# A skip-window LSTM: where the state is returned to its layout, and in how many products

## The chip, the core and the metric

The kernel runs on one core of a Trainium2 chip. The metric is the device time of one execution in microseconds (us). Five engines work side by side, each in its own program order, and wait for one another through semaphores: TensorE (PE, with its weight loads PEld), VectorE (DVE), ScalarE (ACT), GpSimd (POOL) and the queue of SyncE (SP), which issues the DMAs.

## The reference

Four residual layers over x of shape (128, 128, 128): two graph layers with norms, a spectral layer and, last, the one that this change touches:

```python
h = relu(einsum('ts,bsh->bth', adj, x @ Wg0 + bg0))
h = relu(einsum('ts,bsh->bth', adj, h @ Wg1 + bg1))
for p in range(1, 5):                          # MAX_SKIP = 4
    nw = T // p
    wins = h[:, :nw * p, :].reshape(B * nw, p, H)
    last = lstm_last(Wih[p-1], Whh[p-1], bih[p-1], bhh[p-1], wins)   # p steps, last h
    h = h.at[:, arange(nw) * p + p - 1, :].set(last)
return x + h
```

For each skip p the sequence is cut into windows of p positions, an LSTM with zero start runs over the p positions of all windows at once, and its last hidden state replaces the last position of each window. Skip p + 1 reads what skip p has written.

## The kernel before

The last part of the program, `lstms`, takes the 128 batches in 8 turns of 16, and each turn in two lanes of 8 batches. For a lane the state is a tile of 128 hidden units (partitions) by 1024 columns, ordered position by position with the 8 batches inside (`p (t b)`). It is held as an upper and a lower part in float32r, `Xhi` and `Xlo`, so that a product of full precision is three fast ones (hi·hi, hi·lo, lo·hi). The tiles of `Xhi` and `Xlo` exist twice, for even and odd turns. `big` holds the input states of all turns as plain float32; turn i's piece is `states(i, l)`.

A turn has K = 11 steps: k = 0, 1 are skip 1 (half of the positions each, 512 columns), k = 2, 3 skip 2 (512 columns), k = 4 to 6 skip 3 (336) and k = 7 to 10 skip 4 (256). In each step come lane 0 and then lane 1; below, (k, l) is step k of lane l. For a unit (k, l):

- TensorE (`of_window`) multiplies the states with the input weights (L1575, 9 matmuls in a window's first step, 12 later) and, from the second step of a window on, the hidden state `Yhi`, `Ylo` with the recurrent weights (L1605, L1608, another 12). It waits until ScalarE has read the lane's gates of the step before (`acts_ready`), ahead of L1605 for `hidden` and ahead of L1608 for `hidden_lo`. The first step of skips 2 to 4 waits at its very start for `hidden` of the step before.
- ScalarE reads the gates out of PSUM (L1646: i, g, f, o) and takes tanh of the cell (L1692; L1670 in skip 1).
- VectorE makes the cell (`cell`: L1724, L1726, L1727, or L1729 in a first step) and, after waiting for the tanh, the hidden state (`outer`): the upper part (L1745), the same product once more in full (`full`, L1748) and their difference, the lower part (L1750). In a window's last step L1745 and L1750 write into `Xhi` and `Xlo`; in the others into `Yhi` and `Ylo`. In steps 0 and 1 the cell of the next unit stands between L1745 and L1748.

Two jobs of neighbouring turns lie in between. For the next turn, ScalarE's `upper` (L1653) and VectorE's `lower` (L1708) make `Xhi` and `Xlo` of a lane out of `big`; they stand in step `PREPARE` = 3. For the turn before, `returned(i - 1, half, lane)` brings the finished states back from hidden-major to position-major: TensorE multiplies `Xhi` and then `Xlo`, 128 strided columns of one batch at a time, with an identity (L1622, 4 batches, 8 matmuls of 128 columns), into the PSUM bank of the lane's f gate, and VectorE adds the bank to the residual in `xr` (L1717, semaphore `res`); then the queue stores `xr` to `out`. There are four returns in a turn (two halves of two lanes), after the units (0, 1), (1, 0), (1, 1) and (2, 0), on TensorE and on VectorE alike. After the last turn four more stand alone. The order of every engine's work is written out by hand in these loops.

## Time and profile before

| | |
|---|---|
| median of 3 runs | 2308.68 us (2308.61 to 2313.93) |
| the profiled execution's own time | 2307.04 us |
| its span | 2305.3 us |
| `lstms` in it | from 1664 us to the end |
| one turn (PE, start of step 0 to the next one's) | 78.3 us |
| PE, DVE, ACT busy in the span | 80%, 76%, 52% |
| granted TensorE clock, mean | 0.813 of full |

The span counts from the first to the last recorded instruction of the profiled execution. Times of rows are microseconds from the start of the span. A busy share is an average over stages; what ends last in one stage is read from the waits of that stage.

### The profile page before, as it was taken

Reading aid. Unit: us, or ns where it says so; the run is one execution under the profiler, and the core shown is the slowest. Engines: PE = TensorE matmul, PEld = TensorE weight load, DVE = VectorE, ACT = ScalarE, POOL = GpSimd, SP = SyncE. Lnnn points to the kernel's source line nnn. Section 1 sums busy time; section 2 is a strip of 40 time slices with the busy share of each in tenths; the row PEclk is TensorE's granted clock in tenths of the full one; section 3 lists DMA queues with packets and bytes.
Section 4 is the critical chain, followed back from the end, with each engine's and each line's share of the span. In section 5 each row is a group of like instructions: output and inputs, shape, how many; then the busy total and the mean of one; then the engine's idle time right before and its main releaser. Section 6 shows DMA issues by size and latency. Waiting matters only on the chain. (4 is left out here: it accounts for less than half of the span.)

```text
span 2305.3 us, 35751 instructions
## 1 busy us (share of the span) xinstructions
PE 1837.3 (80%) x9135; PEld 1428.0 (62%) x9135; DVE 1742.1 (76%) x7369; ACT 1208.3 (52%) x2947; POOL 116.7 (5%) x335
## 2 busy tenths in 40 slices
PE   3688899888439960499936999999589998999998
PEld 3566676666314320355625777777478887898887
DVE  5899999999889888766756655665377777777776
ACT  0255555555226760377623555555366666666665
POOL 0001110110000000000002111110000000000000
PEclk6555555555559985699978999999789999999998
DMA  4100000000000000000000000000201001101100
GB/s 125 42 1 0 0 0 0 0 0 0 1 1 1 1 1 0 1 2 3 3 11 10 19 27 18 18 18 27 83 1 37 10 28 37 37 1 37 37 19 19
DMA packets 29404, 38.99 MB, mean 17 GB/s; under 512 B 2749, under 2 KB 21886, under 8 KB 28030
## 3 DMA queue, kind: packets, MB, share of 16 engines
q1 hardware_dynamic: 29310, 37.88, 5.0%
q8 instruction: 42, 0.69, 0.1%
q14 instruction: 52, 0.43, 0.1%
HBM read 20.57 MB, written 17.30 MB: 16 GB/s over the span
## 5 line engine op out<-in xcount | busy, mean ns | idle before, releaser
L1646 ACT ACTIVATE ls_g<-ls_gates,ls_lbias 128x256 f32<-128x256 f32 (+2 forms) x624 | 304.0, 563 | 111.9 <-PE ls_gates L1608 57.5
L1575 PE MATMUL ls_gates<-ls_Xhi,ls_Wih_hi 128*128 128x256 f32 (+2 forms) x624 | 215.7, 357 | 65.0 <-DVE ls_Xhi L1745 45.8
L1575 PE MATMUL ls_gates<-ls_Xhi,ls_Wih_lo 128*128 128x256 f32 (+2 forms) x624 | 211.9, 352 | 0.0
L1575 PEld LDWEIGHTS ls_gates<-ls_Xhi,ls_Wih_hi 128*128 128x128 f32 x624 | 128.3, 206 | 78.8 <-DVE ls_Xhi L1745 50.2
L644 ACT ACTIVATE eig_mu<-eig_pS,tiny 128x1 f32<-128x1 f32 x126 | 32.9, 261 | 245.2 <-PE eig_pS L714 240.4
L1575 PE MATMUL ls_gates<-ls_Xlo,ls_Wih_hi 128*128 128x256 f32 (+2 forms) x624 | 142.9, 347 | 0.2
L721 PE MATMUL eig_pP<-IAQ,eig_u 128*128 128x128 f32 x252 | 95.7, 480 | 49.3 <-DVE eig_u L492 47.4
L1397 ACT ACTIVATE g_lane<-g_B 128x512 f32<-128x512 f32 x128 | 74.3, 593 | 115.7 <-PE g_B L1472 64.0
L1575 PEld LDWEIGHTS ls_gates<-ls_Xhi,ls_Wih_lo 128*128 128x128 f32 x624 | 128.3, 206 | 8.6
L1692 ACT ACTIVATE ls_g<-ls_c 128x512 f32<-128x512 f32 (+2 forms) x144 | 70.2, 487 | 115.7 <-DVEq L1731 115.7
L686 PE MATMUL eig_pD<-big,L_W 128*128 (+1 forms) x256 | 123.9, 586 | 2.5 <-ACT eig_pD L612 2.4
L721 PEld LDWEIGHTS eig_pP<-IAQ,eig_u 128*128 128x128 f32 x252 | 60.0, 296 | 105.2 <-DVE eig_u L492 105.2
L714 PEld LDWEIGHTS eig_pS<-eig_c,ones 128*128 128x128 f32 x252 | 60.0, 296 | 93.1 <-DVE eig_c L424 81.0
L1575 PEld LDWEIGHTS ls_gates<-ls_Xlo,ls_Wih_hi 128*128 128x128 f32 x624 | 108.4, 202 | 13.7 <-DVE ls_Xlo L1750 2.2
L1091 ACT ACTIVATE g_lane<-x,g_ln_ba,g_ln_ra 128x128 f32 (+1 forms) x256 | 101.8, 481 | 25.2 <-DVE g_ln_ba L1100 25.2
L1605 PE MATMUL ls_gates<-ls_Yhi,ls_Whh_hi 128*128 128x256 f32 (+2 forms) x384 | 112.6, 312 | 0.0
L1605 PE MATMUL ls_gates<-ls_Yhi,ls_Whh_lo 128*128 128x256 f32 (+2 forms) x384 | 112.4, 312 | 0.0
L714 PE MATMUL eig_pS<-eig_c,ones 128*128 128x3 f32 x252 | 70.9, 351 | 42.9 <-DVE eig_c L424 31.4
L1324 DVE TENSOR_TENSOR x<-x,g_B 128x512 f32 (+1 forms) x64 | 44.0, 688 | 79.4 <-PE g_B L1447 65.6
L725 PE MATMUL eig_pQ<-IAQ,eig_u 128*128 128x128 f32 x252 | 93.9, 474 | 0.0
L716 PE MATMUL eig_pX<-IAQ,eig_xm 128*128 128x128 f32 x252 | 92.7, 469 | 0.0
L825 DVE SCALAR_TENSOR_TENSOR eig_prod<-eig_shifts,eig_d,eig_R 128x64 f32<-128x64 f32 x384 | 91.7, 282 | 0.8
(467 smaller groups left out, 5039.7 us busy)
## 6 DMA issues: line engine op xcount, KB each, us to landing
rest<-x SPq DMA_DIRECT2D x16, 512.0 KB, 2.6
ls_xr<-rest SPq DMA_DIRECT2D x8, 1024.0 KB, 4.8
out<-ls_xr SPq DMA_DIRECT2D x16, 512.0 KB, 3.2
raw_Wih<-in_Wih SPq DMA_DIRECT2D x1, 1024.0 KB, 4.9
raw_Whh<-in_Whh SPq DMA_DIRECT2D x1, 1024.0 KB, 6.8
scratch<-g_lane SPq DMA_DIRECT2D x32, 16.0 KB
g_lane<-scratch SPq DMA_DIRECT2D x1, 512.0 KB, 3.8
L_W<-in_L_W SPq DMA_DIRECT2D x2, 128.0 KB
```

The lines of the kernel that those rows point to most:

```text
L686: last = nc.tensor.matmul(pD[j][:, half * 2 * P:(half + 1) * 2 * P], T["L0_W1"][:, j * P:(j + 1) * P], big[:, bass.ds(of_pair(k, l) + half ...
L714: nc.tensor.matmul(pS[:, 0:3], ones[:, :], c3[:, :], start=True, stop=True).then_inc(sums_ready, 1)
L716: nc.tensor.matmul(pX[:, 0:P], xm[:, :].broadcast_to([P, P]), ident, start=True, stop=True).then_inc(xrow_ready, 1)
L721: nc.tensor.matmul(pP[:, 0:P], u[:, :].broadcast_to([P, P]), A, start=True, stop=True).then_inc(prow_ready, 1)
L725: nc.tensor.matmul(pQ[:, 0:P], u[:, :].broadcast_to([P, P]), Qt, start=True, stop=True).then_inc(qrow_ready, 1)
L825: link.mark(nc.vector.scalar_tensor_tensor(prod[:, k, :], x[:, :], d[:, row:row + 1], Rs[:, t + 1, k, :], ALU.subtract, ALU.mult))
L1091: last = nc.scalar.activation(h[lane][:, b * P:(b + 1) * P], x[:, bass.ds(of_pair(k, lane) + b * P, P)], ACT.Relu, bias=N["b"][:, r:r + 1] ...
L1397: nc.scalar.activation(dst(l), banks[l][:, bank, :], func, bias=bias).then_inc(S[kept], 1)
L1575: return nc.tensor.matmul(G[l][:, q, 0:n].rearrange("p (w b) -> p w b", b=LB), Wx[w][:, w0 + q * P:w0 + (q + 1) * P], view(X(i, l, part), ...
L1605: nc.tensor.matmul(G[l][:, q, 0:n], Wh[w][:, w0 + q * P:w0 + (q + 1) * P], Y[l][0][:, 0:n], start=False, stop=False)
L1646: return nc.scalar.activation(g[l][GATE[q]][:, 0:n], G[l][:, GATE[q], 0:n], ACT.Tanh if q == "g" else ACT.Sigmoid, bias=bias[:, (skip - 1) ...
L1692: nc.scalar.activation(g[l][2][:, 0:n], c[l][:, 0:n], ACT.Tanh).then_inc(tanh_ready, 1)
```

## The change

Four things are altered, all in `lstms`.

1. The `full` product of a window's last step is written into `big` and no longer into the lane's third gate tile. It goes to `states(i, l)` read as `p (b t)`, so that each batch's 128 positions are contiguous there. VectorE still walks it position by position with the 8 batches innermost: neighbouring elements are 128 elements (512 bytes) apart. The following difference (`lo`) reads the same strided view.
2. A return multiplies that contiguous float32 copy with the float32 identity: 4 matmuls in place of 8, and the float32r identity `identr` is gone.
3. The returns are dealt over four steps. On TensorE they come after (0, 1), (2, 0), (4, 0) and (7, 0), on VectorE after (1, 0), (2, 0), (4, 0) and (7, 0). The f gate's matmuls of (3, 0) and (3, 1), (5, 0) and (8, 1) now wait for the add before them.
4. `upper` and `lower` for the next turn move from step 3 to steps 8 and 9: `upper` after lane 0's tanh, `lower` after lane 1's `outer`.

```diff
-    identr = sb("identr", [P, P], F32R)
-    PREPARE = 3
+    AFTER = {(0, 1): (0, 0), (2, 0): (0, 1), (4, 0): (1, 0), (7, 0): (1, 1)}
+    ADDED = {(1, 0): (0, 0), (2, 0): (0, 1), (4, 0): (1, 0), (7, 0): (1, 1)}
+    READER = {(3, l): (0, l) for l in range(LLANES)} | {(5, 0): (1, 0), (8, 1): (1, 1)}
...
-                    if k == PREPARE and q == GATE["f"] and i:
-
-                        p.wait_ge(res, part_of(i - 1, 1, l))
+                    if (k, l) in READER and q == GATE["f"] and i:
+
+                        p.wait_ge(res, part_of(i - 1, *READER[k, l]))
...
                 if half:
                     p.wait_ge(res, part_of(i, 0, l))
+                    if i < LTURNS - 1:
+                        p.wait_ge(acts_ready, num(i + 1, 3 if l == 0 else 6, l))
                 else:
                     p.wait_ge(hidden_lo, num(i, K - 1, l))
                 for b in range(LB // 2):
-                    for part in range(2):
-                        last = nc.tensor.matmul(G[l][:, GATE["f"], b * P:(b + 1) * P], X(i, l, part)[:, half * LB // 2 + b:W:LB], identr[:, :],
-                                                start=(part == 0), stop=(part == 1))
+                    first = (half * LB // 2 + b) * P
+                    last = nc.tensor.matmul(G[l][:, GATE["f"], b * P:(b + 1) * P], states(i, l)[:, first:first + P], ident, start=True, stop=True)
...
-                        if k == PREPARE and i < LTURNS - 1:
-                            upper(i + 1, l)
+                        if l == 0 and k in (8, 9) and i < LTURNS - 1:
+                            upper(i + 1, k - 8)
...
                 if s == skip - 1:
                     hi, lo = (view(X(i, l, part), skip, s, w1, nw) for part in range(2))
+                    first = w1 * skip + s
+                    full = states(i, l).rearrange("p (b t) -> p t b", b=LB)[:, first:first + (nw - 1) * skip + 1:skip, :]
...
-                        if i and k == 2 and l == 0:
-                            returned(i - 1, 1, 1)
-                        if k == PREPARE and i < LTURNS - 1:
-                            lower(i + 1, l)
+                        if i and (k, l) in ADDED:
+                            returned(i - 1, *ADDED[k, l])
+                        if l == 1 and k in (8, 9) and i < LTURNS - 1:
+                            lower(i + 1, k - 8)
```

How the instructions stand now. TensorE, at the start of the second turn, from the end of unit (0, 1) to the end of (1, 0); L1622 is the return, whose pair of rows stands four times, and the digits of a tile are its lane and, behind the underscore, its even or odd turn:

```order
L1575 MATMUL ls_gates1<-ls_Xlo1_1,ls_Wih_hi 128x512 x3
L1622 MATMUL ls_gates0<-ls_identr,ls_Xhi0_0 128x128
L1622 MATMUL ls_gates0<-ls_identr,ls_Xlo0_0 128x128
...
L1575 MATMUL ls_gates0<-ls_Xhi0_1,ls_Wih_hi 128x512
...
L1575 MATMUL ls_gates0<-ls_Xlo0_1,ls_Wih_hi 128x512 x3
L1622 MATMUL ls_gates1<-ls_identr,ls_Xhi1_0 128x128
```

The same place in the changed kernel, to the end of unit (1, 0) and the start of (1, 1); `IAQ` holds the float32 identity:

```order
L1576 MATMUL ls_gates1<-ls_Xlo1_1,ls_Wih_hi 128x512 x3
L1625 MATMUL ls_gates0<-IAQ,big 128x128 x4
L1576 MATMUL ls_gates0<-ls_Xhi0_1,ls_Wih_hi 128x512
...
L1576 MATMUL ls_gates0<-ls_Xlo0_1,ls_Wih_hi 128x512 x3
L1576 MATMUL ls_gates1<-ls_Xhi1_1,ls_Wih_hi 128x512
```

Four matmuls stand for eight, and no return follows (1, 0) any more. VectorE in the changed kernel, step 8 of a late turn: the end of (8, 1) and the start of (9, 0), and further down the same between (9, 1) and (10, 0); L1704 is `lower`:

```order
L1748 TENSOR_TENSOR ls_Ylo1<-ls_g1_1,ls_Yhi1 128x256
L1704 TENSOR_TENSOR ls_Xlo0_0<-big,ls_Xhi0_0 128x1024
L1720 TENSOR_TENSOR ls_g0_0<-ls_g0_0,ls_g2_0 128x256
L1722 TENSOR_TENSOR ls_c0<-ls_c0,ls_g1_0 128x256
...
L1748 TENSOR_TENSOR ls_Ylo1<-ls_g1_1,ls_Yhi1 128x256
L1704 TENSOR_TENSOR ls_Xlo1_0<-big,ls_Xhi1_0 128x1024
L1720 TENSOR_TENSOR ls_g0_0<-ls_g0_0,ls_g2_0 128x256
```

Before, steps 8 and 9 had nothing between the units, and the two `lower` (L1708) stood behind the units of step 3, as here behind (3, 0):

```order
L1745 TENSOR_TENSOR ls_Xhi0_1<-ls_g3_0,ls_g2_0 128x64x8
L1748 TENSOR_TENSOR ls_g1_0<-ls_g3_0,ls_g2_0 128x512
L1750 TENSOR_TENSOR ls_Xlo0_1<-ls_g1_0,ls_Xhi0_1 128x64x8
L1708 TENSOR_TENSOR ls_Xlo0_0<-big,ls_Xhi0_0 128x1024
L1724 TENSOR_TENSOR ls_g0_1<-ls_g0_1,ls_g2_1 128x512
L1726 TENSOR_TENSOR ls_c1<-ls_c1,ls_g1_1 128x512
```

So each `lower` now stands ahead of a cell of 256 columns, (9, 0) and (10, 0), where it stood ahead of one of 512 or 336.

## Rows read from the trace of the kernel before

**Rows 1.** The page: shares of the chain that ended last.

```profile
PE 20%; DVE 5%; ACT 2%; issue 0%; DVEq 0%
```

**Rows 2.** One turn: us, busy PE, PEld, DVE, ACT, POOL, granted clock, DMA.

```profile
1819.86:1898.17 78.31, 72.22 (x412) 66.16 (x411) 60.41 (x118) 49.98 (x104) 0.00 (x0) 0.96 0.08 28
```

**Rows 3.** Timeline of TensorE, a return between two units; start us, duration us.

```profile
1745.77 0.23 PE L1622 MATMUL ls_gates<-ls_identr,ls_Xhi 128*128 128x128 f32 x1
...
1747.51 0.45 PE L1575 MATMUL ls_gates<-ls_Xhi,ls_Wih_hi 128*128 128x512 f32 x1
```

**Rows 4.** Timeline of TensorE: full-precision 128x128 products of `layers`, two records each.

```profile
1440.90 1.95 PE L1447 MATMUL g_B<-U,g_lane 128*128 128x128 f32 x16
```

**Rows 5.** Timeline of TensorE in steps 1 to 3: return (1, 0), units (2, 0), (3, 0).

```profile
1832.65 0.45 PE L1622 MATMUL ls_gates<-ls_identr,ls_Xhi 128*128 128x128 f32 x1 [0.67 <-DVE ls_xr L1717]
...
1834.63 0.59 PE L1575 MATMUL ls_gates<-ls_Xhi,ls_Wih_hi 128*128 128x512 f32 x1
...
1840.06 0.44 PE L1575 MATMUL ls_gates<-ls_Xhi,ls_Wih_hi 128*128 128x512 f32 x1
...
1842.21 0.39 PE L1575 MATMUL ls_gates<-ls_Xhi,ls_Wih_hi 128*128 128x512 f32 x1
```

**Rows 6.** Timeline of VectorE in steps 3 and 4: lower, (3, 1), lower, (4, 0).

```profile
1853.55 1.22 DVE L1708 TENSOR_TENSOR ls_Xlo<-big,ls_Xhi 128x1024 fp32r<-128x1024 f32 x1
...
1859.39 1.22 DVE L1708 TENSOR_TENSOR ls_Xlo<-big,ls_Xhi 128x1024 fp32r<-128x1024 f32 x1
1860.53 0.50 DVE L1729 TENSOR_TENSOR ls_c<-ls_g 128x336 f32<-128x336 f32 x1
...
1863.03 0.50 DVE L1729 TENSOR_TENSOR ls_c<-ls_g 128x336 f32<-128x336 f32 x1
```

**Rows 7.** Timeline of TensorE: start of (4, 1), start of L1605 of (5, 0).

```profile
1858.20 0.42 PE L1575 MATMUL ls_gates<-ls_Xhi,ls_Wih_hi 128*128 128x336 f32 x1 [3.26 <-DVE ls_Xhi L1745]
...
1863.11 0.32 PE L1605 MATMUL ls_gates<-ls_Yhi,ls_Whh_hi 128*128 128x336 f32 x1
```

**Rows 8.** Timeline of VectorE: (9, 0), then the cells of (9, 1) and (10, 0).

```profile
1890.70 0.42 DVE L1724 TENSOR_TENSOR ls_g<-ls_g 128x256 f32<-128x256 f32 x1
1891.03 0.42 DVE L1726 TENSOR_TENSOR ls_c<-ls_c,ls_g 128x256 f32<-128x256 f32 x1
...
1892.45 0.42 DVE L1745 TENSOR_TENSOR ls_Yhi<-ls_g 128x256 fp32r<-128x256 f32 x1 [0.54 <-ACT ls_g L1692]
...
1893.59 0.42 DVE L1724 TENSOR_TENSOR ls_g<-ls_g 128x256 f32<-128x256 f32 x1
...
1896.48 0.42 DVE L1724 TENSOR_TENSOR ls_g<-ls_g 128x256 f32<-128x256 f32 x1
```

**Rows 9.** Timeline of ScalarE in steps 8 and 9: tanh (8, 0), gates and tanh (8, 1).

```profile
1886.22 0.42 ACT L1692 ACTIVATE ls_g<-ls_c 128x256 f32<-128x256 f32 x1 [0.64 <-DVEq L1731]
1886.82 1.57 ACT L1646 ACTIVATE ls_g<-ls_gates,ls_lbias 128x256 f32<-128x256 f32 x4 [0.18 <-PE ls_gates L1608]
```

**Rows 10.** Timeline of TensorE: L1605 of (10, 0), start of (10, 1), next turn's (0, 0).

```profile
1893.93 0.28 PE L1605 MATMUL ls_gates<-ls_Yhi,ls_Whh_hi 128*128 128x256 f32 x1
...
1895.32 0.28 PE L1575 MATMUL ls_gates<-ls_Xhi,ls_Wih_hi 128*128 128x256 f32 x1
...
1898.17 0.39 PE L1575 MATMUL ls_gates<-ls_Xhi,ls_Wih_hi 128*128 128x512 f32 x1
```

**Rows 11.** Groups by line and form, whole span: busy us, mean ns.

```profile
L1653 ACT ACTIVATE ls_Xhi<-big 128x1024 fp32r<-128x1024 f32 x16 | 16.6, 1042 | 15.4 <-PEq L1865 15.4
L1748 DVE TENSOR_TENSOR ls_g<-ls_g,ls_c 128x512 f32<-128x512 f32 x32 | 22.1, 690 | 3.5
L839 DVE TENSOR_REDUCE eig_resc<-eig_R 128x128 f32<-128x256 f32 x21 | 8.9, 425 | 2.2 <-DVE eig_R L829 0.3
L1435 ACT ACTIVATE big<-g_B 128x512 f32 x26 | 26.9, 1134 | 37.2 <-PE g_B L1447 37.2
L1397 ACT ACTIVATE g_lane<-g_B 128x512 f32<-128x512 f32 x128 | 74.3, 593 | 115.7 <-PE g_B L1472 64.0 <-PE g_B L1447 49.7 <-PE g_B L1494 1.9
```

More of the change, by code:

```diff
@@ L1532, in lstms @@
     K = len(plan)
-    PREPARE = 3
+    AFTER = {(0, 1): (0, 0), (2, 0): (0, 1), (4, 0): (1, 0), (7, 0): (1, 1)}
+    ADDED = {(1, 0): (0, 0), (2, 0): (0, 1), (4, 0): (1, 0), (7, 0): (1, 1)}
+    READER = {(3, l): (0, l) for l in range(LLANES)} | {(5, 0): (1, 0), (8, 1): (1, 1)}
     step = sem("p6_step"); in_ready = sem("p6_in"); gates_ready = sem("p6_gates"); acts_ready = sem("p6_acts")
     cell_ready = sem("p6_cell"); tanh_ready = sem("p6_tanh"); hidden = sem("p6_hidden"); back = sem("p6_back"); res = sem("p6_res"); stored = sem("p6_stored")
-    ig_made = sem("p6_ig_made"); ig_ready = sem("p6_ig"); f_ready = sem("p6_f"); hidden_lo = sem("p6_hidden_lo"); ident_ready = sem("p6_ident"); x_back = [sem(f"p6_x_back{t}") for t in range(2)]; cut = sem("p6_cut")
+    ig_made = sem("p6_ig_made"); ig_ready = sem("p6_ig"); f_ready = sem("p6_f"); hidden_lo = sem("p6_hidden_lo"); x_back = [sem(f"p6_x_back{t}") for t in range(2)]; cut = sem("p6_cut")
     GATE = {"i": 0, "f": 1, "g": 2, "o": 3}
     UNITS = [(k, l) for k in range(2) for l in range(LLANES)]
-    assert plan[PREPARE][:2] == (2, 1) and LTURNS % 2 == 0
+    assert all(plan[k][1] == 0 for k, _ in AFTER) and all(plan[k][1] == 1 for k, _ in READER)
     def view(t, skip, s, w1, nw):
@@ L1755, in turn @@
                     outer(i, k, l, (lambda: cell(i, *UNITS[u + 1])) if u + 1 < len(UNITS) else None)
-                    if i and u:
-                        half, lane = UNITS[u - 1]
-                        returned(i - 1, half, lane)
+                    if i and (k, l) in ADDED:
+                        returned(i - 1, *ADDED[k, l])
                 for k in range(2, K):
```

15 lines of the change are left out of this document (5 added, 10 removed).

## The prediction, made before the changed kernel was run

> **What bounds the kernel now.** I read the page's chain first: it names mostly TensorE, and no DMA [rows 1]. The window of one turn comes next: 78.3 us, VectorE busy 60.4 us of it, the granted clock 0.96 of full [rows 2]. 60 of 78 looks like room, so the third view is VectorE's timeline in steps 8 to 10, and it shows none: the unit (9, 0) runs L1724, L1726, L1727, then 0.54 us in which VectorE waits for ScalarE's tanh, then L1745, L1748, L1750, and the next unit's cell starts 2.89 us after this one's; so does the one after [rows 8]. TensorE's timeline has 2.85 us between (10, 1) and the next turn's (0, 0) [rows 10]. In a third of the turn the two are level: VectorE is idle there, but in order, behind its own tanh. What TensorE's timeline still shows of waits is 3.26 us ahead of (4, 1), for VectorE's hidden state, and 0.67 us ahead of the return (1, 0) [rows 5, 7]. So the reader is to see two bounds that take turns: TensorE's matmuls in most places, VectorE's in-order chain close behind. A change that takes work from TensorE and gives it to VectorE has to be followed along VectorE's chain.
>
> **What TensorE saves.** Eight matmuls of a return push the next unit back by 1747.51 - 1745.77 = 1.74 us [rows 3]. The nearest row for the new one is a full-precision 128x128 product with contiguous weights: 16 records, two to a product, take 1.95 us with the last one's own duration in it, at most 0.12 each [rows 4]; four products take 8 x 0.12 = 0.95 us. That is 0.8 us a return, 28 returns within turns: 22 us if TensorE were the bound everywhere. The unit (2, 0), behind three returns and the 0.67 us wait, takes 1840.06 - 1834.63 = 5.43 us together with the return behind it, so 3.7 without it, where the like unit (2, 1) takes 2.15 us [rows 5]. That is half the clock for nearly all of it, and another 1.5 us a turn could come back. I follow the time from the end of one turn on.
>
> **End of a turn (upper and lower in steps 8 and 9).** `upper` (1.04 us [rows 11]) now starts when tanh (8, 0) ends, at 1886.64; the gates of (8, 1), which began at 1886.82, begin at about 1887.7 [rows 9]. VectorE was a little behind them, so its cell of (8, 1) is 0.7 us late. `lower` adds 1.14 us (start to next start [rows 6]): the cell of (9, 0) is 1.85 us late and its L1745 ends at 1892.45 + 1.85 + 0.42 = 1894.7. L1605 of (10, 0) wanted that at 1893.93 [rows 8, 10]: TensorE waits 0.8 us. The second `upper` starts behind tanh (9, 0), at 1894.3, and the gates of (9, 1), which then start at 1895.3, are read by about 1896.9; (10, 1) started at 1895.32 [rows 10] and needs that bank. The next turn's (0, 0) is 1.6 us late. VectorE is worse off: cell (9, 1) has to wait for gate g at 1896.1 (2.5 us late), the second `lower` makes cell (10, 0) 3.7 us late. The gates of (10, 1) are queued on ScalarE behind tanh (10, 0), so they are read at 1903.5, and (0, 1) of the next turn, which needs them and could start at 1901.9, waits 1.6 us more.
>
> **Start of the next turn.** VectorE comes to cell (0, 0) two units of 2.89 us after cell (10, 0) at 1900.15, at 1905.9. With this cell, ScalarE's gate i of (0, 1) and the tanh, L1745 of (0, 0) is at 1907.4. From here four operations of 0.69 us make a unit [rows 11], 2.76 us, so L1745 of (1, 0) is at 1912.9 and (2, 0), which needs it, starts at 1913.7, 15.5 us into a turn counted from 1898.17. Before it is 1834.63 - 1819.86 = 14.8. All that fewer and shorter returns give ahead of (2, 0) is gone: with them TensorE alone would be there 2 us earlier. From (2, 0) to (3, 0) it was 1842.21 - 1834.63 = 7.6 us [rows 5]; now 2.1, 0.6 of wait for `hidden_lo`, 0.95 and 2.1, 5.7 us at full clock or 7.3 if the half-clock stretch stays. (3, 0) stands at 21.2 to 22.8 instead of 22.35: -1.1 to +0.5 us.
>
> **Middle.** With `lower` gone from step 3, (3, 1) ends 0.35 us sooner. But (5, 0) has a new wait: its f matmuls need the add of return (1, 0), which VectorE does after `outer` of (4, 0). The cell of (4, 0) can start at 1859.4 instead of 1860.53, `outer` ends 2.50 us later, the add takes 0.7 [rows 6, 11]: 1862.6. Eight matmuls of the states are still to come then (0.16 us each), so L1605 of (5, 0) starts at 1863.9, where it was 1863.11 [rows 7]: +0.8 us. The return (1, 0) itself lies in TensorE's wait ahead of (4, 1) and costs nothing; without that cover it would be 0.95 us. The waits at (3, l) and (8, 1) come long after their adds.
>
> Without anything for the strides, a turn changes by -0.3 to +1.3 us, seven turns by -2 to +9.
>
> **The strided write and read.** No row of before has VectorE writing at a step of 512 bytes. Below, it costs nothing: L839 reads 256 elements at just that step in 425 ns [rows 11], what 256 contiguous ones take (0.42 us [rows 8]). Above, the same tile `big`, written by ScalarE at a step of 32 bytes (L1435), takes 1134 ns where 512 contiguous columns take 593 (L1397) [rows 11]: 1.06 ns more per element, 0.5 us for 512, 0.25 for 256. A gain is excluded: the contiguous form is the fastest of these rows. I take each by its nearest row: the write at 1 ns per element, the read at nothing. On VectorE's chain ahead of (2, 0) stand the writes of (10, 0), (10, 1), (0, 0), (0, 1): 0.25 + 0.25 + 0.5 + 0.5 = 1.5 us; ahead of the add for (5, 0) that of (3, 1), 0.5 us. So +2.0 us a turn, +1.7 to +3.3 in all.
>
> The Trainium skill (SBUF — State Buffer, SBUF: two separate sides) says SBUF has 16-byte lines and that each access crossing to a new one pays a penalty, so that only up to 4 fp32 elements of stride are free. By that rule the read of L1750 would pay as well as the write. L839 goes against it for reads, L1435 agrees for writes.
>
> **Sum.** 2307.0 (the profiled execution's own time) + 7 x 2.5 = 17.5, + 1.5 for the first turn, which has no return but the same writes in steps 0 and 1, - 1 for the last four returns (each 0.8 shorter at full clock, three on the end's path, perhaps nothing at half clock) = 2325. The median of the runs is 1.6 us above the profiled execution: 2327 us.
>
> **Rivals.**
> 1. *Both strides free*: -2 to +9 us, 2305 to 2318. For it: L839. Chance 0.27.
> 2. *The read pays too*: the same four plus one units again, +2.0 us a turn, +14 and some on the first turn: 2333 to 2350. For it the rule above, against it L839, whose pairs alternate between only two places, where here eight follow one another. Chance 0.20.
> 3. *Faster: TensorE's work sets every turn.* The point that decides it is VectorE's lateness behind `lower`: L1745 of (9, 0) ended at 1892.87 and was wanted at 1893.93 [rows 8, 10], slack 1.06 us. If ScalarE and VectorE absorbed the moved work within it, 4 x 0.8 + 1.5 of clock + 0.35 at (4, 1) = 5.05 us a turn came back, 35 us: 2273. Against it: 1.04 + 1.14 us are put there twice into a chain that has no gap but the tanh's. Chance 0.10.
> 4. *The new product does not do what it says*: if four full-precision products took as long as the eight, 0.8 us more each, TensorE would lose only the part not hidden by its waits, at most 1.7 us a turn: inside my range.
>
> **How the numbers follow.** My forecast (write pays, read does not, 2317 to 2337) has 0.40, the rivals 0.27, 0.20 and 0.10, 0.03 is left for others. 2327 is its middle. 2305 to 2350 takes in the first two rivals and leaves out about 2 in 10. A measurement of this kernel tells about 0.3%, 7 us, from no change. Slower by more is nearly all of the forecast and of rival 2 and a part of rival 1: 0.68; within 0.3% most of rival 1: 0.20; faster 0.12.
>
> **What would show it.** Right (lines of the changed kernel): a return's matmuls push the next unit back by about 0.95 us; L1746, `full`, in a last step near 1.2 us for 512 columns, and L1748, `lo`, at 0.69; TensorE waits ahead of (0, 1), (2, 0), at f of (5, 0) and in step 10; a turn of 80 to 81.6 us. Wrong: L1746 at 0.69 (rival 1), L1748 at 1.2 (rival 2), a turn near 73 us with TensorE never waiting in steps 8 to 10 (rival 3). The least sure step is the half-clock stretch: more waits could bring more of it, 1.5 us each.

## The result, and the profile after

The changed kernel takes 2363.65 us (median of 4 runs, 2361.09 to 2366.79), the kernel before on the same chip 2311.3 (2308.61 to 2314.99): a ratio of 1.0226, 95% interval 1.0204 to 1.0248. The prediction was 2327 us, with a range of 2305 to 2350: slower was right, the size was not. The profiled execution took 2366.79 us, its span 2365.1. The two profiled executions differ by 59.8 us, of which 8.3 lie ahead of `lstms`: its first matmul is at 1672.75 us instead of 1664.45. The change does not touch that part, and the same start scatters from 1664.26 to 1673.84 us over the profiles of the versions below that leave it as it is. So turns are compared from their own starts. The kernel before took 2309 to 2315 us (medians) beside the groups of versions below, and each version is given with its ratio to the runs of before beside it.

The chain that ended last, from the page, against [rows 1]:

```profile
DVE 14%; PE 9%; ACT 5%; issue 1%; DVEq 0%
```

TensorE had 20% of it and has 9; VectorE went from 5 to 14. One turn, with the columns of [rows 2], and in the second line seven microseconds of it, most of them unit (2, 0) and the return behind it:

```profile
1924.88:2010.16 85.28, 73.13 (x412) 63.89 (x411) 66.44 (x119) 49.70 (x102) 0.00 (x0) 0.92 0.08 25
1939.00:1946.00 7.00, 5.14 (x13) 3.76 (x14) 6.75 (x10) 2.54 (x5) 0.00 (x0) 0.51 0.00 0
```

A turn is 85.3 us instead of 78.3; VectorE is busy 6.0 us longer in it, and the granted clock fell from 0.96 to 0.92. In the second line it is 0.51 of full: the lower of TensorE's two levels, called half clock below. The groups by line and form, which answer to [rows 11] (in the changed kernel L1746 is `full`, L1748 is `lo`; the last line is `lo` of the kernel before, L1750):

```profile
L1748 DVE TENSOR_TENSOR ls_Xlo<-big,ls_Xhi 128x512 fp32r<-128x512 f32 x48 | 50.9, 1061 | 1.6
L1746 DVE TENSOR_TENSOR big<-ls_g,ls_c 128x512 f32<-128x512 f32 x32 | 34.2, 1069 | 3.5
L1746 DVE TENSOR_TENSOR ls_g<-ls_g 128x512 f32<-128x512 f32 x16 | 10.9, 684 | 0.0
...
L1750 DVE TENSOR_TENSOR ls_Xlo<-ls_g,ls_Xhi 128x512 fp32r<-128x512 f32 x48 | 33.2, 692 | 1.6
```

The same instruction at the same line takes 684 ns into `ls_g` and 1069 into `big`: the write at a step of 512 bytes costs 0.38 us for 512 elements. The read back out of `big` costs nearly as much (1061 ns, 692 before). TensorE's timeline answers to [rows 3, 5, 7, 10]; the turn's (0, 0) is at 1924.88, L1625 is the return, and what ended a wait stands in brackets:

```profile
1919.89 0.39 PE L1606 MATMUL ls_gates<-ls_Yhi,ls_Whh_hi 128*128 128x256 f32 x1 [0.95 <-DVE ls_Yhi L1743]
...
1928.47 0.47 PE L1576 MATMUL ls_gates<-ls_Xhi,ls_Wih_hi 128*128 128x512 f32 x1 [1.33 <-ACT ls_g L1642]
...
1930.65 1.05 PE L1625 MATMUL ls_gates<-IAQ,big 128*128 128x128 f32 x8
...
1940.86 0.79 PE L1576 MATMUL ls_gates<-ls_Xhi,ls_Wih_hi 128*128 128x512 f32 x1 [4.22 <-DVE ls_Xhi L1743]
...
1948.56 0.39 PE L1576 MATMUL ls_gates<-ls_Xhi,ls_Wih_hi 128*128 128x512 f32 x1
...
1964.27 0.42 PE L1576 MATMUL ls_gates<-ls_Xhi,ls_Wih_hi 128*128 128x336 f32 x1 [1.81 <-DVE ls_Xhi L1743]
...
1969.43 0.65 PE L1576 MATMUL ls_gates<-ls_Xhi,ls_Wih_hi 128*128 128x336 f32 x1 [0.81 <-DVE ls_xr L1713]
...
1971.84 0.48 PE L1606 MATMUL ls_gates<-ls_Yhi,ls_Whh_hi 128*128 128x336 f32 x1
```

The return is down from 1.74 to 1.05 us, as meant. In front of (2, 0) TensorE now waits 4.22 us, and then runs the unit at half clock (0.79 and 0.63 us where a record of 512 columns at full clock is 0.39). VectorE in the same stretch is what it waits for:

```profile
1935.68 1.07 DVE L1748 TENSOR_TENSOR ls_Xlo<-big,ls_Xhi 128x512 fp32r<-128x512 f32 x1
1936.66 0.69 DVE L1743 TENSOR_TENSOR ls_Xhi<-ls_g,ls_c 128x512 fp32r<-128x512 f32 x1
1937.27 0.69 DVE L1725 TENSOR_TENSOR ls_c<-ls_g 128x512 f32<-128x512 f32 x1
1938.10 1.04 DVE L1746 TENSOR_TENSOR big<-ls_g,ls_c 128x512 f32<-128x512 f32 x1
1939.18 1.03 DVE L1748 TENSOR_TENSOR ls_Xlo<-big,ls_Xhi 128x512 fp32r<-128x512 f32 x1
1940.13 0.68 DVE L1743 TENSOR_TENSOR ls_Xhi<-ls_g,ls_c 128x512 fp32r<-128x512 f32 x1
```

From one L1743 to the next it is 3.5 us (1936.66, 1940.13), no gap between; the prediction had four operations of 0.69 us, 2.76. The moved work at the end of a turn answers to [rows 6, 8]: after `lower`, the cell of the next unit starts 4.1 us behind the last one's, where it was 2.89:

```profile
1913.60 0.42 DVE L1720 TENSOR_TENSOR ls_g<-ls_g 128x256 f32<-128x256 f32 x1 [0.46 <-ACT ls_g L1642]
...
1916.53 1.22 DVE L1704 TENSOR_TENSOR ls_Xlo<-big,ls_Xhi 128x1024 fp32r<-128x1024 f32 x1
1917.66 0.42 DVE L1720 TENSOR_TENSOR ls_g<-ls_g 128x256 f32<-128x256 f32 x1
```

### The profile page after: what moved, and what is told of

Its sections match the earlier page's. It is cut to its first block and busy times, and to the rows that moved or that the text cites. A ratio compares the mean times of both kernels' runs of the same rounds, so it can differ in the third digit from the quotient of the medians.

```text
span 2365.1 us, 35752 instructions
## 1 busy us (share of the span) xinstructions
PE 1851.5 (78%) x9124; PEld 1418.1 (60%) x9135; DVE 1789.8 (76%) x7368; ACT 1206.6 (51%) x2947; POOL 116.9 (5%) x335
## 5 line engine op out<-in xcount | busy, mean ns | idle before, releaser
L1576 PE MATMUL ls_gates<-ls_Xlo,ls_Wih_hi 128*128 128x256 f32 (+2 forms) x624 | 150.6, 361 | 13.3 <-DVE ls_Xlo L1748 13.1
L1606 PE MATMUL ls_gates<-ls_Yhi,ls_Whh_hi 128*128 128x256 f32 (+2 forms) x384 | 118.0, 326 | 6.2 <-DVE ls_Yhi L1743 6.2
L1606 PE MATMUL ls_gates<-ls_Yhi,ls_Whh_lo 128*128 128x256 f32 (+2 forms) x384 | 114.8, 318 | 0.0
```

The lines of the kernel that those rows point to most:

```text
L1576: return nc.tensor.matmul(G[l][:, q, 0:n].rearrange("p (w b) -> p w b", b=LB), Wx[w][:, w0 + q * P:w0 + (q + 1) * P], view(X(i, l, part), ...
L1606: nc.tensor.matmul(G[l][:, q, 0:n], Wh[w][:, w0 + q * P:w0 + (q + 1) * P], Y[l][0][:, 0:n], start=False, stop=False)
```

## The experiments

Starts of units are read from TensorE's timelines and counted from the (0, 0) of their turn.

### The change in two halves: places alone, format alone

`e1_place`: the order of the changed kernel, the return of before, `full` contiguous in `g`.

```diff
-                    full = states(i, l).rearrange("p (b t) -> p t b", b=LB)[:, first:first + (nw - 1) * skip + 1:skip, :]
...
-                    last = nc.tensor.matmul(..., states(i, l)[:, first:first + P], ident, start=True, stop=True)
+                    for part in range(2):
+                        last = nc.tensor.matmul(..., X(i, l, part)[:, half * LB // 2 + b:W:LB], identr[:, :], start=(part == 0), stop=(part == 1))
```

> Placement alone: the changed kernel's order of returns, of their readers and of the upper and lower halves of the next turn, but each return again eight products from X, and the full product again contiguous in g. Theory F (the two VectorE strides are the cause: 0.38, 0.27 and 0.18 us on each of two instructions per output row, 48 us of VectorE in the trace): the time comes back to within 8 us of before, 2303 to 2319, and a turn is under 79.5 us. Theory P (the places are the cause, above all the halves of the next turn cut in steps 8 and 9, and the returns of upper positions that now stand between later windows): it stays at 2345 or more, a turn at 83 or more. Theory S (each has a part, since the strides lengthen the steps in which the moved work stands): 2325 to 2345, a turn of 80 to 83.

`e2_format`: `before` with the opposite edit (strided `full` in `big`, four products), nothing moved.

> Format alone: the order of the kernel before, but each return is four full-precision products from the copy that VectorE writes into big, strides and all. Theory F: the loss stays, 2345 to 2370. Theory P: within 8 us of before or below it, since a return takes 1.0 us of TensorE in place of 1.74. Theory S: 2320 to 2345.

Measured: places alone 2338.97 us, ratio 1.0102 (1.0081 to 1.0122); format alone 2339.02, 1.0111 (1.0094 to 1.0129). Their product is 1.0214, the full change measured 1.0226: two parts of about equal size that simply add, and both inside what theory S expected. F and P each explain half. A turn is 81.6 and 81.9 us on average where before it is 78.5 (the changed kernel 85.3, k1 to k5 below from 75.9 to 84.1; all from the starts of (0, 0) in turns 1 to 7).

### Late halves alone given back

`e3_early`: `upper` and `lower` again in step 3.

```diff
-                if i > 1:
-                    a.wait_ge(back, part_of(i - 2, 1, l))
...
-                        if l == 0 and k in (8, 9) and i < LTURNS - 1:
-                            upper(i + 1, k - 8)
+                        if k == 3 and i < LTURNS - 1:
+                            upper(i + 1, l)
```

> The changed kernel with the upper and lower halves of the next turn cut in step 3 again (the wait of the upper half on the returns goes, as no return reads X any more). Theory F: no more than 8 us off the changed kernel, since the 2.1 us that the two lower halves take on VectorE only change their place: 2356 to 2372. Theory P, if the late halves are its main part: 2350 or less, with the last windows of a turn back at their spacing of before.

Measured: 2355.98 us, 1.0188 (1.017 to 1.0207). To move the late halves back gives about 8 us of the 52 when the rest of the change is there. The gaps at (0, 1) and in step 10 go, but TensorE's wait ahead of (4, 1) grows from 1.81 to 2.88 us and the one at f of (5, 0) from 0.81 to 1.90: `lower` is in VectorE's way in step 3 as well. A turn of this kernel also has more half clock (0.90 granted instead of 0.92), so the 8 us are not the price of the late halves alone.

### The strides alone

`e4_rows`: the changed kernel, `full` in the order of X, the step of eight elements moved to TensorE's weight load. `e5_rows_old` is the same in the order of before.

```diff
-                    full = states(i, l).rearrange("p (b t) -> p t b", b=LB)[:, first:first + (nw - 1) * skip + 1:skip, :]
+                    full = view(states(i, l), skip, s, w1, nw)
...
-                    ... states(i, l)[:, first:first + P], ident, ...
+                    ... states(i, l)[:, half * LB // 2 + b:W:LB], ident, ...
```

> The changed kernel without the VectorE strides: the full product goes into big in the order of X (runs of eight elements), lower half read from the same, and each return's four full-precision products take their stationary columns eight elements apart. Theory F: both instructions fall back to about 0.69, 0.51 and 0.42 us, VectorE gets its 48 us back, and the time falls to 2305 to 2330, unless the loads of strided fp32 columns cost a return as much as it gained (then near 2330). Theory P: 2350 or more.

> Order of the kernel before, four full-precision products with stationary columns eight elements apart from a copy that VectorE writes in the order of X: no VectorE stride, places as before. The columns by eight took 0.475 us a product in the first measurement (two passes), so a return is 1.9 us against 1.74 before: 2311 to 2320. If full-precision products cost more at these places than their time on TensorE: above 2325.

Measured: `e4_rows` 2333.94 us, 1.0089 (1.0071 to 1.0108); `e5_rows_old` 2307.33, 0.9987 (0.9973 to 1.0001). So at the dealt places the strides cost 1.0226 less 1.0089, 32 us, and at the old ones 1.0111 less 0.9987, 29 us: all the format's loss is the two strides. These are net figures, since the kernel without the strides also has the longer return (its weights now lie eight elements apart). What is left without them is the places' part, 1.0089, as with the old return (1.0102) within the intervals. And four full-precision products of strided columns are no worse than the eight float32r ones they replace.

### What a step costs

Two kernels that leave out the computation and run single instructions: 512 elements a partition at different steps (`m1_steps`), and the two instructions of the changed kernel in two orders (`m2_pairs`).

> Not the kernel: the reference's computation is left out, and single instructions are measured with operands at different steps (VectorE and ScalarE over 512 elements a partition; TensorE with moving and stationary operands). From the traces: VectorE at 0.6 to 0.7 us dense, and about 0.38 us more where its write or one of its reads steps 512 bytes; the read of pairs 128 elements apart no more than dense. If only elements that share 16 bytes are cheap, steps of 2 and 3 elements cost little or nothing and 4 and more the full price, for reads as for writes. If the price follows the bytes spanned, it grows with the step up to 16 elements and beyond. If a price is only paid on writes, the reads all take the dense time.

> Not the kernel: the reference's computation is left out, and VectorE's two instructions (the full product, and the lower half made from it) are measured alone, per skip, in the order in which the changed kernel runs through them (eight batches, 512 bytes apart, innermost) and in another order: two batches innermost, then the positions, then the four pairs of batches. In the first measurement a read of pairs 128 elements apart took 0.696 us against 0.692 dense, and eight 128 apart 1.031. If two open lines are kept apart for writes as for reads, the pair order takes 0.69 at skip 1; at skip 2, where each 16 bytes still hold two elements, 0.69 as well; at skips 3 and 4 (one or two elements in 16 bytes) 0.6 to 0.8 over 336 and 0.6 over 256. If pairs are free only for reads, the full product takes 1.03 at skip 1 and the lower half 0.69. GpSimd's copy across is measured beside them.

Groups by form in `m1_steps`, mean ns of one behind the comma, VectorE first: dense (L67), written at a step of 2, 3, 4 and 8 elements (L70, L73, L76, L79), read at 2 and 4 (L85, L91); eight places 512 bytes apart, written (L109), read (L115), both (L118) and both inputs read so (L121); two places 512 bytes apart (L129) and four (L131).

```profile
L67 DVE TENSOR_TENSOR S<-B,K 128x512 f32<-128x512 f32 x6 | 4.2, 692 | 0.2
L70 DVE TENSOR_TENSOR S<-B,K 128x512 f32<-128x512 f32 x6 | 4.2, 694 | 0.2
L73 DVE TENSOR_TENSOR S<-B,K 128x512 f32<-128x512 f32 x6 | 5.1, 846 | 0.2
L76 DVE TENSOR_TENSOR S<-B,K 128x512 f32<-128x512 f32 x6 | 6.4, 1070 | 0.2
L79 DVE TENSOR_TENSOR S<-B,K 128x512 f32<-128x512 f32 x6 | 6.8, 1135 | 0.2
L85 DVE TENSOR_TENSOR S<-B,K 128x512 f32<-128x512 f32 x6 | 4.2, 692 | 0.2
L91 DVE TENSOR_TENSOR S<-B,K 128x512 f32<-128x512 f32 x6 | 6.5, 1091 | 0.2
L109 DVE TENSOR_TENSOR S<-B,K 128x512 f32<-128x512 f32 x6 | 6.2, 1031 | 0.2
L115 DVE TENSOR_TENSOR S<-B,K 128x512 f32<-128x512 f32 x6 | 6.2, 1031 | 0.2
L118 DVE TENSOR_TENSOR S<-B,K 128x512 f32<-128x512 f32 x6 | 6.1, 1023 | 0.2
L121 DVE TENSOR_TENSOR S<-B,RC 128x512 f32<-128x512 f32 x6 | 7.5, 1249 | 0.2
L129 DVE TENSOR_TENSOR S<-B,K 128x512 f32<-128x512 f32 x6 | 4.2, 696 | 0.2
L131 DVE TENSOR_TENSOR S<-B,K 128x512 f32<-128x512 f32 x6 | 6.2, 1032 | 0.2
```

These lines show why L839 misled the prediction. L839 of the kernel reads pairs 128 elements apart; such a read costs nothing (696 against 692), and a read that goes round four places at the same step costs the full price (1032). The step was the same, the pattern was not. A strided read and a strided write in one instruction are paid once (1023). A write at a step of four elements pays 1070, one of eight 1135; the price does not grow with the step in that proportion. The Trainium skill (SBUF — State Buffer, SBUF: two separate sides) states that SBUF has 16-byte lines that need at least two hits each, and concludes that one can stride up to four fp32 elements for free; these rows agree with the two hits (a step of 2 free, of 3 dearer) and not with the four: a step of 4 already costs 1070 to 1091.

In `m2_pairs`, with two batches innermost (pair order), `full` at skip 1 (L67) pays in full and `lo` (L70) does not; in the changed kernel's order both pay (L73, L76).

```profile
L67 DVE TENSOR_TENSOR S<-B,K 128x512 f32<-128x512 f32 x6 | 6.3, 1057 | 0.2
L70 DVE TENSOR_TENSOR RD<-S,RC 128x512 fp32r<-128x512 f32 x6 | 4.2, 700 | 0.2
L73 DVE TENSOR_TENSOR S<-B,K 128x512 f32<-128x512 f32 x6 | 6.2, 1032 | 0.2
L76 DVE TENSOR_TENSOR RD<-S,RC 128x512 fp32r<-128x512 f32 x6 | 6.2, 1031 | 0.2
```

So alternating between two places is free for a read and not for a write.

### The read's half of the stride taken away

`v6_pairs` is `e2_format`, and `v6d_pairs_dealt` the changed kernel, with `full` and `lo` in pair order.

```diff
+                    o, tc = (t[:, 0:n].rearrange("p (w c b) -> p c w b", c=LB // 2, b=2) for t in tiles_[:2])
+                    hi, lo = (X(i, l, part).rearrange("p (t c b) -> p c t b", c=LB // 2, b=2)[:, :, every, :] for part in range(2))
+                    full = states(i, l).rearrange("p (c b t) -> p c t b", c=LB // 2, b=2)[:, :, every, :]
```

> The format alone (order of the kernel before, four full-precision products from big, which took 2339 us) with the full product and the lower half run through in pairs of batches. Theory F (in this kernel the format costs by the strides alone): if pairs are free at skips 1 and 2, 36 to 40 of the 48 us of VectorE come back and the time is 2314 or less, and below before as far as the return's 0.7 us of TensorE counts: 2290 to 2314. Theory R (the four full-precision products in these places cost by themselves): above 2320.

> The changed kernel with the same pair order. The strides cost about 26 us at the places of before and 30 at the dealt ones (the kernel without them took 2334), so most of that comes back: 2330 to 2342, and 20 to 28 us more than its counterpart at the places of before, which is then the price of the places once more, now with short returns. Theory F, that the places are free once windows are short: within 8 us of it.

Measured: 2340.01 us, 1.0111 (1.0085 to 1.0136), and 2353.23, 1.0181 (1.0159 to 1.0204). Theory F missed for the first, since it had hoped for the write as well, and the second lies above its 2330 to 2342 us for the same reason. The first time lies where theory R had it, but R's reason does not hold, as the four products cost no time at these places in `e5_rows_old`. The read's part came back on VectorE (`lo` 750 ns in place of 1070 for 512, 13.5 us of its busy time). The time of the first did not move; the changed kernel gained 10 us, and its average turn went from 85.3 to 84.2 us. A turn of `e2_format` and one of `v6_pairs`, columns as above:

```profile
1918.39:2000.30 81.91, 71.86 (x413) 65.08 (x412) 66.31 (x118) 50.14 (x104) 0.00 (x0) 0.92 0.08 27
```

```profile
1916.17:1998.10 81.93, 71.81 (x413) 64.76 (x412) 64.66 (x118) 50.18 (x104) 0.00 (x0) 0.92 0.08 26
```

1.65 us less VectorE, and the same turn. In the starts of the units, (4, 1) comes 1.0 us sooner (37.84 for 38.87), (8, 0) 0.5 (63.94 for 64.41), and (8, 1) at the same time (67.75, 67.76): (8, 0), 2.8 us long at full clock, takes 3.8. That extra microsecond is half clock alone: TensorE does not wait in the unit, and eight of its first matmuls start 0.21 us apart instead of 0.12. What VectorE gave was eaten by half clock. That made half clock a suspect for the whole loss.

### The other layout

X, Y, the gates and the state held batch by batch, so that no step is over four elements: with the old return (`v5a_bm_eight`), four products at the old places (`v5b_bm_four`), the change as it is (`v5c_bm_dealt`).

```diff
-        return t.rearrange("p (t b) -> p t b", b=LB)[:, first:first + (nw - 1) * skip + 1:skip, :]
+        return t.rearrange("p (b t) -> p b t", b=LB)[:, :, first:first + (nw - 1) * skip + 1:skip]
```

> The kernel before with X, Y, the gates and the state held batch by batch instead of position by position, so that each window is read and written one to four elements apart, a return's columns are contiguous, and ScalarE's write of the state in the layers (1134 ns) has no stride. If short strides are free for VectorE and TensorE: 2280 to 2305 (16 us of ScalarE gone in the layers, of which a part shows; a return under 1.74 us). If strides of two to four elements are paid: above 2315, with the hidden and lo instructions of skips 2 to 4 above 0.69, 0.51 and 0.42 us, or with matmuls of skip 4 longer than those of skip 1.

> The batch-by-batch layout at the places of the kernel before, and each return four full-precision products from the copy in big, now written one to four elements apart. The eight cheap matmuls and the four full-precision ones cost about the same on this path (the kernel with eight at the dealt places took 2339 us, that with four and no VectorE stride 2334), so if short strides are free it ends within 8 us of the batch-by-batch kernel with eight. If the return's 0.7 us does count at these places: 10 us or more below it. If short strides are paid it lies above it, as two more instructions per window step over them.

> The changed kernel in the batch-by-batch layout: dealt returns, four products, no long stride. Against the kernel with the same layout, the same products and the places of before it gives the price of the places once no long stride is paid. Placement alone cost 24 us over before (1.0102), the format alone 26 (1.0111), both 52: if the two are independent this kernel is 20 to 28 us above its counterpart; if the places only cost because the windows are long, under 12.

Measured: 2467.59, 2469.44 and 2468.71 us, ratios 1.0671, 1.0676 and 1.0678: far slower, and all three alike, as the expectations had it for paid short strides. TensorE's matmuls of the states at the window's step, in `v5b_bm_four`, where before has 295 ns for 256 columns:

```profile
L1574 PE MATMUL ls_gates<-ls_Xhi,ls_Wih_hi 128*128 128x256 f32 x240 | 98.7, 411 | 11.3 <-DVE ls_Xhi L1743 11.3
```

`m1_steps` has the reason by itself: 16 matmuls of 512 columns, the moving operand (the one streamed through the weights) dense (L186), at a step of 2 elements (L192), in runs of eight (L210), as timelines of TensorE. These three stretches are at full clock.

```profile
46.28 3.79 PE L186 MATMUL G<-R,RS 128*128 128x512 f32 x16
...
50.81 7.41 PE L192 MATMUL G<-R,RS 128*128 128x512 f32 x16
...
75.38 3.99 PE L210 MATMUL G<-R,RS 128*128 128x512 f32 x16
...
80.15 1.90 PE L216 MATMUL G<-RS,RC 128*128 128x128 f32 x16
...
82.87 3.83 PE L222 MATMUL G<-RS,RC 128*128 128x128 f32 x16
88.11 4.75 PE L228 MATMUL G<-K,A 128*128 128x128 f32 x32
```

A moving operand pays double at a step of two elements, where VectorE pays nothing. The last three rows are weights: f32r contiguous (L216) and by eight (L222), 0.12 and 0.24 us each, and full precision contiguous (L228), 0.3. With TensorE so loaded (busy 94.3 of a turn's 99.1 us) neither the kind of return nor the places make a difference. That fits losses on VectorE's chain, which show only where that chain is the later one; the 512-byte strides are in none of these three.

### Half clock: filling TensorE's waits

The fill is a run of matmuls of weights by weights, read by nobody, into the gate bank that the next unit overwrites.

```diff
+            def fill(i, k, l, count):
+                if count:
+                    p.wait_ge(ig_ready, num(i, k, l))
+                for _ in range(count):
+                    nc.tensor.matmul(G[l][:, GATE["i"], :], Wx[0][:, 0:P], Wh[0][:, 0:CH], start=True, stop=True)
...
+                    fill(i, k - 1, l, FILL.get((k, l), 0))
                     p.wait_ge(hidden, num(i, k - 1, l))
```

> The kernel before, with matmuls of 128x512 that nothing reads in TensorE's two long waits of a turn: 10 ahead of the unit (4, 1), where it waited 3.26 us, 6 ahead of (7, 1), where it waited 2.16 (0.236 us each at full clock, 2.4 and 1.4 us). They go into the bank of gate i of the coming window once ScalarE has read it. Theory K (the half-clock stretches that follow the waits are on the path): the stretch after (4, 1), 3.6 to 4 us in each turn, goes, and with it up to 1.8 us a turn: 2295 to 2308. Theory N (the stretches lie where TensorE is ahead anyway): 2308 to 2318. If the added matmuls run past the wait they delay the window: above 2318.

> The changed kernel, with 14 such matmuls ahead of (2, 0), where TensorE waited 4.22 us, and 6 ahead of (4, 1), 1.81 us. Theory K: the two stretches of 7.2 us in each turn go or shrink to those of the kernel before, 16 us of half clock fewer in all at least, the unit (2, 0) takes 2.1 us and not 4.4, and the time falls by 10 to 30 us: 2334 to 2354. Theory N: within 6 us of 2364.

> The kernel with four products of strided columns at the old places (2307 us), with the fill of the kernel before: 10 ahead of (4, 1), 6 ahead of (7, 1). Theory K: 2290 to 2304. Theory N: within 5 us of 2307. The format and the fill should add, as they touch different places.

> The format alone (2339 us), with 13 such matmuls ahead of the return (1, 0), where TensorE waited 3.62 us for VectorE's res, and 5 ahead of (7, 1), 1.86 us. Theory K: its loss against before is for the most part half clock, 31 us more of it than before at up to half a microsecond each, so it falls by 10 to 25 us: 2314 to 2329. Theory V (VectorE's longer chain sets these places, the clock is a side effect): within 6 us of 2339.

> The changed kernel without VectorE strides (dealt places, four products of strided columns, 2334 us, a turn of 81.6), with the fill: 9 matmuls ahead of (2, 0), where TensorE waited 2.46 us, 4 ahead of (4, 1), 1.11 us. Against the kernel of the same format at the old places with the fill (2293, turn 75.9) it gives the price of the places with no half clock in either. If the places cost by themselves as much as in the unfilled pair (24 us): 2312 to 2322, a turn of 78.5 to 80. If they cost mostly by half clock: 2293 to 2303. If the fill does nothing here: 2330 to 2338.

```
                                       us        ratio    interval
k1  before, filled                     2296.51   0.993    0.9916 to 0.9943
k2  changed, filled                    2353.81   1.0177   1.0163 to 1.0191
k3  no strides, old places, filled     2292.61   0.9911   0.9897 to 0.9925
k4  format alone, filled               2332.28   1.0082   1.0068 to 1.0096
k5  no strides, dealt places, filled   2327.31   1.0071   1.0053 to 1.0089
```

One turn of k3 (the window ends 0.1 us behind it) and one of k2, columns as above, then TensorE ahead of (2, 0) in k2, the fill and what follows it:

```profile
1898.72:1974.70 75.98, 73.39 (x429) 66.31 (x428) 60.12 (x119) 50.03 (x104) 0.00 (x0) 1.00 0.09 29
```

```profile
1920.31:2004.90 84.59, 74.70 (x432) 64.96 (x431) 66.59 (x119) 49.43 (x102) 0.00 (x0) 0.98 0.08 26
```

```profile
1931.95 3.38 PE L1574 MATMUL ls_gates<-ls_Whh_hi,ls_Wih_hi 128*128 128x512 f32 x14
1936.45 0.50 PE L1584 MATMUL ls_gates<-ls_Xhi,ls_Wih_hi 128*128 128x512 f32 x1 [1.12 <-DVE ls_Xhi L1751]
...
1939.36 0.97 PE L1584 MATMUL ls_gates<-ls_Xlo,ls_Wih_hi 128*128 128x512 f32 x3 [1.25 <-DVE ls_Xlo L1756]
```

With the wait filled the clock stays at 1.00 through (2, 0), and the unit's matmuls take 0.39 us again. That is half clock shown as a cost of waiting: the kernel before got 0.7% from its cure, a gain that nothing in the change was about. But in the changed kernel the unit that now runs at full clock stops after six matmuls for 1.25 us, for VectorE's `lo`: the half clock lay behind VectorE's lateness and gave only 10 us back. Theory K (half clock is on the path) holds for before, and as the reason of the loss it falls. With little half clock on either side, the change costs 2353.8 - 2296.5 = 57 us, no less than the 52 of the unfilled pair. k4 is inconclusive by itself, 7 us below its unfilled pair and between its two theories: it left a wait of 3.77 us at (4, 1) unfilled, and the granted clock of its turns is 0.96 to 0.98.

k3, k5 and k2 differ by one part of the change at a time (k2 also by its shorter return, and each fills its own waits), with a granted clock of 0.98 to 1.00 in their turns. Starts of units in one turn of each, us from its (0, 0); for k3, k5 and k2 (from 2004.91 us on) it is a turn that has 1.00 throughout:

```
unit        before  changed  |   k3     k5     k2
(0, 1)        2.09     3.60  |   2.09   3.63   3.63
(2, 0)       14.77    15.98  |  14.73  14.42  16.12
(3, 0)       22.32    23.68  |  20.81  21.26  23.14
(5, 0)       40.59    42.42  |  38.66  38.87  41.48
(5, 1)       45.16    49.44  |  42.70  44.62  47.25
(8, 0)       61.39    66.42  |  58.95  60.85  64.23
(10, 1)      75.49    82.28  |  73.04  76.71  80.08
next (0, 0)  78.3     85.3   |  75.9   79.8   83.1
```

k5 less k3 is the places: +1.7 us between (5, 0) and (5, 1), +1.8 between (8, 0) and (10, 1), and 1.5 at (0, 1) that is gone again by (2, 0). k2 less k5 is the strides: +1.7 by (2, 0), +2.6 by (5, 1), +3.4 by (8, 0). With no half clock at all, then, a turn loses 3.9 us by the places (79.8 against 75.9) and 3.3 by the strides (83.1). The other turns of k5 and k2 have one half-clock stretch at (5, 0) and are 1.5 us longer; with them the average turns are 80.5 and 84.1, 4.6 us for the places and 3.6 for the strides, and by the ratios it is 37 us of the whole time for the places and 24 for the strides. k5 missed its expectation: it lies above the 2312 to 2322 us for places that cost what they did in the unfilled pair (24 us). The wait in (5, 0), in k5, is that of the f gate for the add of return (1, 0), which stands behind `outer` of (4, 0) on VectorE:

```profile
1942.43 0.43 PE L1584 MATMUL ls_gates<-ls_Xhi,ls_Wih_hi 128*128 128x336 f32 x1 [0.18 <-DVE ls_Xhi L1749]
...
1946.85 0.43 PE L1584 MATMUL ls_gates<-ls_Xhi,ls_Wih_hi 128*128 128x336 f32 x1 [1.73 <-DVE ls_xr L1720]
```

### A copy by GpSimd

`v7_pool` is k3 with the copy across made by GpSimd, idle in this stage, from the contiguous `full`, and with 5 more filling matmuls ahead of the return (1, 0).

```diff
+                    pool.wait_ge(hidden_lo, num(i, k, l))
+                    nc.gpsimd.tensor_copy(turned[i % 2][l][:, :].rearrange("p (b t) -> p t b", b=LB)[:, first:first + (nw - 1) * skip + 1:skip, :],
+                                          view(states(i, l), skip, s, w1, nw)).then_inc(across, 1)
```

> The kernel of the old places with the fill (2293 us), its copy written by VectorE in the order of X, and GpSimd, idle in this stage, copying it across into a buffer of its own (1.05 us for 512 columns in the second measurement, 0.6 us without the stride), from which a return is four full-precision products of contiguous columns; 5 more filling matmuls ahead of the return (1, 0). A return then takes 1.0 to 1.2 us in place of 1.9 to 2.2. If TensorE bounds the turn wherever a return stands: up to 3.6 us a turn, 2265 to 2280. If the first windows are bound by VectorE's chain, so that TensorE waits in front of the return (1, 0) and of (2, 0) for what it saved: 2283 to 2295. If GpSimd's copies slow VectorE (its instructions above 0.69 us for 512) or come late for the first return: above 2295.

Measured: 2307.47 us, 0.9985 (0.9974 to 0.9997), by the ratios 17 us more than k3. VectorE's cell (L1750), hidden (L1767) and the copy:

```profile
L1661 POOL COPY ls_turned<-big 128x512 f32<-128x512 f32 x48 | 70.7, 1473 | 313.2 <-DVE ls_Xlo L1774 313.2
L1750 DVE TENSOR_TENSOR ls_c<-ls_g 128x512 f32<-128x512 f32 x48 | 42.1, 876 | 4.0 <-ACT ls_g L1667 4.0
L1767 DVE TENSOR_TENSOR ls_Xhi<-ls_g,ls_c 128x512 fp32r<-128x512 f32 x32 | 27.5, 858 | 8.2 <-ACT ls_c L1691 8.2
```

They took 685 and 689 ns in k3, and the copy alone 1052 in `m2_pairs`: the two engines slow each other. The Trainium skill (SBUF — State Buffer, Who interferes with whom) says that a VectorE instruction with two SBUF inputs contends with a GpSimd one that reads SBUF; these rows agree. What a short return is worth by itself stays open: every kernel that has one also has the strides or this copy.

## Why the prediction was wrong, step by step

Predicted were 2.5 us a turn, measured are 6.8 (85.3 less 78.5). Two steps failed. The strided read, put at nothing, costs as much as the write; and the places, put at nearly nothing, cost about as much as the two strides.

- **The bounds now**: right. TensorE and VectorE's chain take turns. With TensorE loaded (the batch-by-batch kernels) the dealt places and the short return change nothing.
- **The return**, 0.95 us predicted: 1.05 with its last matmul's own duration in it. Right as a duration. What it is worth in time no run shows by itself: the four products of strided columns in `e5_rows_old` push the next unit back by 1.7 us, as before.
- **End of a turn**: the next (0, 0) 1.6 us late predicted; from (8, 0) to it are now 18.9 us instead of 16.9. TensorE waits 0.95 us for L1606 of step 10 (0.8 predicted) and 1.33 at (0, 1) (1.6). Right, 0.4 too small.
- **Start of the next turn**: the prediction counted from where (0, 0) stood before, so 2.0 us are to be added to the starts of now. (2, 0) comes at 18.0; predicted 15.5 and 1.5 for the writes. (3, 0) comes at 25.7; predicted 21.2 to 22.8 and 1.5. With the read's 1.5 as well that is 18.5, and 24.2 to 25.8, which holds within 0.5 us: the chain was right up to here, the price of one of its instructions was not.
- **The strided read**, taken as free: the first step that failed. It costs 0.37 us for 512 elements, as much as the write, and stands in the same places. Rival 2 had worked out +2.0 us a turn at 1 ns per element; at the measured prices (0.37 for 512, 0.18 for 256) it is 1.5. `v6d_pairs_dealt`, which takes most of it away, is 1.1 us a turn shorter. L839, the row the step rested on, has the same step in another pattern. The rule of the Trainium skill (SBUF — State Buffer) quoted beside rival 2 was right in this, that the read pays as well. Of the write, 0.5 us for 512 predicted, 0.38 measured: right in kind and a third too dear, from a row of another engine. Its four units and one are 1.5 us a turn and not 2.0, so the two strides are 3.0 together; the pairs of kernels with and without them give 3.4 to 3.7.
- **Middle**: the second step that failed. A wait for the add at f of (5, 0) was predicted, and is there. L1606 was to be at 44.0 us, 47.0 with both strides at their measured prices; it is at 49.0 in the same count. In k5, which has no strides and little half clock, that wait is 1.73 us and makes the unit 1.7 us longer; the prediction had L1605 0.8 us late by it. What followed was left out. In before TensorE's half-clock stretch ends ahead of L1605 (0.48 us records from 1858.84 to 1861.94); now it takes in the whole unit and the first four matmuls of L1606 (0.48 us a record from 1967.30 to 1972.68), and (5, 1) is another 0.6 us later. And "the waits at (3, l) and (8, 1) come long after their adds" looked at the readers alone: the return (1, 1) itself now stands behind (7, 0), (7, 1) waits 0.78 us for VectorE and 0.49 more for `lo`, and (8, 0) is another 0.7 us later.
- **The sum**: the middle of the forecast without strides was 0.5; with 3.0 for the strides, 2.0 at L1606, 0.6 and 0.7 behind it that makes 6.8 us a turn. From the profiles, the first turn is 4.4 us longer (81.5 instead of 77.1; 1.5 predicted), the six turns behind it 6.8 each (2.5 predicted), the last turn with its returns 6.1 (98.9 instead of 92.8; 1.5 predicted). That is 51 of the 52 us between the medians, where 18 were predicted.
- **The places** were put at -2 to +9 us in all, and are 21 to 24 (`e4_rows`, `e1_place`), 3.1 us a turn, of which a long return may be a part, since both have it. With the strides at 29 to 32 us, where 15.5 were predicted, both terms were too small by about the same amount. The places' part is spread over three steps of a turn: its end, (5, 0) and (7, 0).
- **The half-clock stretch**, called the least sure step: more waits did bring more of it (0.92 for 0.96). Filling them gave back 10 us in the changed kernel and 16 in before, so it is not where the difference comes from.
- **Rival 1** (both free) fell by the rows of L1746 and L1748; **rival 3** (TensorE sets every turn) by the waits; **rival 2** gave 2333 to 2350 and was nearest: right in its mechanism, and below the 2363.65 us by what the places cost. **Rival 4** fell with the return at 1.05 us.

## What to carry to other kernels

A row stands for another instruction only if its whole pattern is the same: how many distinct places it goes round, not the step alone, and for which engine. Where two engines take turns as the bound, an instruction moved into the other's chain counts at its full length, and each return, add and wait that is moved has to be followed one unit further than its reader. And look at what follows TensorE's long waits before looking at its work: 16 matmuls a turn that nobody reads took 0.7% off the kernel before, and no version with the shorter return was faster than that.

## What the runs showed of the hardware

- Matmuls that nobody reads, put into TensorE's waits, kept its granted clock up (1.00 in a turn of k3, 0.96 in before). k3, which has no 512-byte strides and fills two waits a turn, is the fastest version: 2292.61 us, 0.9911 (0.9897 to 0.9925) of before. Its interval overlaps that of k1, 0.993.
- A step of two fp32 elements is free for VectorE (694 ns for 692) and doubles the time of matmuls whose moving operand has it (7.41 us for 3.79). ScalarE took 1064 ns to write eight places 512 bytes apart and 1062 to read them, 629 dense.
- A strided read and a strided write in one VectorE instruction cost no more than one (1023 ns); two strided inputs 1249.
- The average turns of two kernels came out equal to 0.1 us while half clock was in them (81.9 in `e2_format` and `v6_pairs`), with 1.65 us less VectorE work in one: where the clock falls behind waits, a small saving may only move the half-clock stretch.
